# One PSUM bank for the normalised tile and one for the attention's results, in the second attention of a two-block layer

## The chip, the cores and the metric

The kernel runs on one core of one Trainium2 chip. The metric is the device time of one execution in microseconds. A core has TensorE (PE in the profile), VectorE (DVE), ScalarE (ACT), GpSimd (POOL) and SyncE (SP), each with a queue of its own that runs in order; they meet only through semaphores. SBUF is the working memory and PSUM the eight banks (128 partitions x 512 float32) into which TensorE writes.

## The reference

The input x has 4 x 1024 rows of 256 numbers, the context 4 x 77 rows. Four additions to x follow each other: a cross attention of one head, a feed-forward layer with a shift along the rows, a second cross attention of 16 heads, and a quantised gated feed-forward layer.

```python
x = x + _L0_xattn_ref(_layernorm(x), ctx_1024, mask_BxS2_bk0, ...)
x = x + _L0_ffn_ref(_layernorm(x), ...)
x = x + _L1_xattn_ref(_layernorm(x), ctx_1024, ctx_1024, mask_Bx1x1xS2_ff0, ...)
x = x + _L1_ffn_ref(_layernorm(x), ...)

def _L1_xattn_ref(query, key, value, mask, Wq, Wk, Wv, Wo):
    q, k, v = (_split_heads(a) for a in (query @ Wq, key @ Wk, value @ Wv))   # 16 heads of 64
    scores = einsum('bhqd,bhkd->bhqk', q, k) / sqrt(64) + mask
    return (softmax(scores) @ v, heads joined) @ Wo
```

The change is in the third addition, the second attention. The `...` stand for weights.

## The kernel before, in words

x stays in SBUF as NT = 32 tiles of 128 rows (`tile(s)`). A first stage runs the first attention and the first feed-forward layer tile by tile, and folds the second attention's weights with the context: `G1` (queries' weights times keys, so that scores are one product of the normalised x) and `VW1` (values times output weights). Then comes the second attention, `step3(s)` for s = 0 to 36, written out once for each engine; each engine runs its own list in that order, and several tiles are under way at once:

- ScalarE normalises tile s+2: it writes `xn3` in float32 (L995), waits for itself, and copies its upper half to `x16` in float16 (L1000). VectorE writes the rest, xn3 - x16, as the second half of x16 (`low_of_x`, L1351). SyncE transposes x16 to `xT3` with a DMA (L587, `transpose_x`), once the earlier step's scores are done.
- TensorE computes the scores of tile s in three groups of heads (5, 5, 6), into banks 3*(s%2)+q, that is 0 to 5 in turn. Each group is six matmuls and a mask matmul (`mask3`).
- VectorE takes the largest of the first group (`largest(0)`, L1372). ScalarE's exponentials of these five heads follow head by head from it (L952, then L958). VectorE then takes the largest of the other groups, subtracts them (`shift`, L1382), sums (`sums`, L1390) what ScalarE exponentiates (L967), and computes the reciprocals (L1398), which end its step. Of the next tile nothing can be exponentiated before they are done.
- GpSimd scales the probabilities of tile s-1 (`scale_probs`, L720, 770 and 462 columns), then computes the power that gives the reciprocal deviations of tiles s+2 and s-3 (L749, which waits for VectorE's L1449), then the low halves of the probabilities (`low`, L729). ScalarE writes the high halves (`high`, L978). SyncE transposes both with DMAs (L596, L601) to `aT`.
- TensorE computes the results of tile i = s-2 behind the scores of tile s: 20 matmuls with the high half of aT, then, behind a wait of its own, 10 with the low half, all 128x256, into bank 6 + i%2.
- VectorE adds the results of tile j = s-3 to x (L1427), then takes statistics of tile s+2 (for L995) and of tile j for the last layer (L1199, L1204, L1444, L1449). Before the change the order of its step is: largest(0) of tile s, low_of_x of tile s+1, the add of tile s-3, the statistics.

In steps 3, 5 and 7 VectorE first takes the scales of the last layer's weights (`row_scales`: L1334, L1336, and L1340, which waits for ScalarE's integer weights, L934 and on); in step 9 it spreads scales (L1346).

Who waits for what around the change: TensorE's results of tile i wait until `x_after_attn3` counts i-1, that is for the add of tile i-2, the last that read the same bank. ScalarE's L995 waits until low_of_x of the tile before is done (`x16_ready`). GpSimd can't read PSUM and doesn't touch xn3.

The buffers touched are declared here:

```python
xn3 = wk(D)                                   # SBUF, 256 columns of work
o_ = banks[6 + i % 2][:, 0:D]                 # TensorE, tile i = s - 2
```

Of the kernel before, what the change touches and what calls it, by code (L numbers as in the profile page):

```python
# [12 lines left out]
ALU = mybir.AluOpType  # L13
# [19 lines left out]
def two_block_kernel(nc, x, ctx_in, keep_mask, add_mask, Wq0, bq0, Wk0, bk0, Wv0, bv0, Wo0, bo0,  # L33
                     W_r, W_k, W_v, mu_r, mu_k, Wq1, Wk1, Wv1, Wo1, clip_x, clip_down,
                     w_gate, w_up, w_down, out):
    B, S, D = x.shape
# [41 lines left out]
    with ExitStack() as ctx:  # L78
# [56 lines left out]
        def col(name, n=1):  # L135
            cols[name] = small[:, at[0]:at[0] + n]
            at[0] += n
            return cols[name]
# [41 lines left out]
        unscale = col("unscale", 2)  # L180
# [10 lines left out]
        banks = [ctx.enter_context(nc.psum_tensor(f"bank{i}", [P, 512], F32)) for i in range(8)]  # L191
# [4 lines left out]
        def wk(n, reset=None):  # L196
            if reset is not None:
                used[0] = reset
            r = work[:, used[0]:used[0] + n]
            used[0] += n  # L200
            assert used[0] <= 8704, used[0]
            return r
# [91 lines left out]
        P16 = [wk(NJ * P).bitcast(F16).rearrange("p (l k) -> p l k", l=2) for _ in range(2)]  # L294
        aT = [wk(NJ * P).bitcast(F16).rearrange("p (j t) -> p j t", t=P) for _ in range(2)]
        assert used[0] >= block1_end
        xn3 = wk(D)
        x16 = wk(D).bitcast(F16).rearrange("p (l c) -> p l c", l=2)
        xT3 = [wk(D).bitcast(F16).rearrange("p (j t) -> p j t", t=P) for _ in range(2)]

# [49 lines left out]
        def wait(eng, s, v):  # L350

            if not isinstance(v, int) or v > 0:
                eng.wait_ge(s, v)
# [98 lines left out]
        def folds(u):  # L452

            return min(u, U_LAST)
# [7 lines left out]
        def all_vw_landed(eng):  # L462
            for j in range(NJ - RING, NJ):
                eng.wait_ge(*vw_landed(j))
# [9 lines left out]
        def is_tile(t):  # L474
            return 0 <= t < NT

        def landed(name, t):

            return n3[f"{name}_{t % 2}"], 16 * (t // 2 + 1)

        def last_landed(half, part):
            return (n3[f"last_{half}"], 16) if part else landed(f"aT_{half}", NT - 1)
# [33 lines left out]
        def batch(s):  # L516
            return s // TB

        def tile(s):
            return x_sb[:, s, :]  # L520
# [545 lines left out]
        def _(dve):  # L1066
            v = nc.vector
# [281 lines left out]
            def low_of_x(t):  # L1349
                dve.wait_ge(n3["x16_high"], t + 1)  # L1350
                v.tensor_tensor(x16[:, 1, :], xn3, x16[:, 0, :], ALU.subtract).then_inc(n3["x16_ready"], 1)  # L1351

            def step3(s):
                n, j = n3, s - 3
# [12 lines left out]
                def largest(q):  # L1367
                    h0, nh = HG[q]
                    dve.wait_ge(n["scores3_done"], 3 * s + q + 1)
                    if q == 0:  # L1370
                        wait(dve, n["max3_scaled"], s)
                    v.tensor_reduce(mx3[:, h0:h0 + nh] if q else nmx, banks[3 * (s % 2) + q][:, 0:nh * L]  # L1372
                                    .rearrange("p (h k) -> p h k", h=nh), AX.X, ALU.max, negate=q == 0)\
                        .then_inc(n["max3_ready"], 1)
# [25 lines left out]
                def last_part(part, low):  # L1400

                    h0, nh = HALVES[1 - part]
                    cols_ = slice(h0 * L, (h0 + nh) * L)
                    b = (NT - 1) % 2
                    if low:
                        dve.wait_ge(n["P16_high"], 2 * NT - 1 + part)
                        dve.wait_ge(*landed("aT_low", NT - 3))
                        v.tensor_tensor(P16[b][:, 1, cols_], es[b][:, cols_], P16[b][:, 0, cols_], ALU.subtract)\
                            .then_inc(n["last_lows"], 1)
                    else:  # L1410
                        heads = es[b][:, cols_].rearrange("p (h k) -> p h k", h=nh)
                        v.tensor_tensor(heads, heads, rec3s[:, h0:h0 + nh].unsqueeze(2).to_broadcast([P, nh, L]), ALU.mult)\  # L1412
                            .then_inc(n["last_probs3"], 1)

                if s == NT:
                    dve.wait_ge(n["rec3_ready"], NT)
                    dve.wait_ge(n["probs3_ready"], 2 * (NT - 1))
                    v.tensor_scalar(rec3s, rec3, PROB_SCALE, None, ALU.mult).then_inc(n["last_rec3"], 1)  # L1418
                    dve.wait_ge(n["last_rec3"], 1)
                    last_part(0, False)  # L1420
                if is_tile(s):
                    largest(0)
                if is_tile(s + 1) and s != 0:
                    low_of_x(s + 1)
                if is_tile(j):
                    dve.wait_ge(n["attn3_out"], j + 1)
                    v.scalar_tensor_tensor(tile(j), banks[6 + j % 2][:, 0:D], unscale[:, 1:2], tile(j), ALU.mult, ALU.add)\  # L1427
                        .then_inc(n["x_after_attn3"], 1)
                if is_tile(s + 2):
                    stats(n, "ln3", s + 2, st3)  # L1430
                if is_tile(j):
# [37 lines left out]
            def first_norm3():  # L1469
                dve.wait_ge(n1["x_after_ffn0"], 2)  # L1470
                step3(-2)
# [4 lines left out]
            def second_norm3():  # L1476
                step3(-1)
                low_of_x(1)
# [6 lines left out]

            dve.wait_ge(n1["x_after_ffn0"], NT)
            steps3(step3)


            n = n4  # L1490
# [123 lines left out]
        def _(pe):  # L1614
            def mm(o_, l, r, start, stop):
                return nc.tensor.matmul(o_, l, r, start=start, stop=stop)  # L1616
# [160 lines left out]
            def step3(s):  # L1777
                n, i = n3, s - 2

                def scores(q):  # L1780
                    h0, nh = HG[q]
                    if q == 0:
                        wait(pe, n["exp3_heads"], s - 1)
                    else:
                        wait(pe, n["scores3_shifted"], 2 * (s - 2) + q)
                    o_ = banks[3 * (s % 2) + q][:, 0:nh * L]
                    for l, r in ((0, 0), (0, 1), (1, 0)):
                        for c in range(NC):
                            mm(o_, xT3[s % 2][:, l * NC + c, :], G1[r][:, batch(s), c, h0 * L:(h0 + nh) * L],
                               c == 0 and l + r == 0, False)  # L1790
                    mm(o_.rearrange("p (h k) -> p h k", h=nh), ones3[:, :],
                       mask3[:, batch(s):batch(s) + 1, :].to_broadcast([P, nh, L]), False, True)\
                        .then_inc(n["scores3_done"], 1)

                if is_tile(s):
                    pe.wait_ge(*landed("xT3_ready", s))
                    if s == 0:
                        pe.wait_ge(n1["relu_ready"], NT)
                    if s == 1:
                        pe.wait_ge(n1["fold_low"], 2 * folds(U_LAST))  # L1800
                    scores(0)
                    scores(1)
                    if s == 0:
                        pe.wait_ge(n1["y2_ready"], NT)
                    scores(2)
                if i == NT - 1:
                    wait(pe, n["x_after_attn3"], i - 1)
                    o_ = banks[6 + i % 2][:, 0:D]
                    for part, (j0, j1) in enumerate(LAST_CHUNKS):
                        pe.wait_ge(*last_landed("high", part))  # L1810
                        for jj in range(j0, j1):
                            for r in range(2):
                                mm(o_, aT[i % 2][:, jj, :], VW1[r][:, jj, batch(i), :], part + r == 0 and jj == j0, False)
                    for part, (j0, j1) in enumerate(LAST_CHUNKS):
                        pe.wait_ge(*last_landed("low", part))
                        for jj in range(j0, j1):
                            last = mm(o_, aT[i % 2][:, NJ + jj, :], VW1[0][:, jj, batch(i), :], False,
                                      part == 1 and jj == j1 - 1)
                    last.then_inc(n["attn3_out"], 1)
                elif is_tile(i):  # L1820
                    wait(pe, n["x_after_attn3"], i - 1)
                    if i == 0:
                        all_vw_landed(pe)
                    pe.wait_ge(*landed("aT_high", i))
                    o_ = banks[6 + i % 2][:, 0:D]
                    for jj in range(NJ):
                        for r in range(2):
                            mm(o_, aT[i % 2][:, jj, :], VW1[r][:, jj, batch(i), :], jj + r == 0, False)
                    pe.wait_ge(*landed("aT_low", i))
                    for jj in range(NJ):  # L1830
                        last = mm(o_, aT[i % 2][:, NJ + jj, :], VW1[0][:, jj, batch(i), :], False, jj == NJ - 1)
                    last.then_inc(n["attn3_out"], 1)

            steps3(step3)

            n = n4
# [99 lines left out]
```

## Time and profile before

| | |
|---|---|
| median of 3 runs | 557.0 us (556.02 to 558.12) |
| the profiled execution | 556.58 us, its span 554.8 us |
| busy: PE / PEld / DVE / ACT / POOL | 498.0 / 352.1 / 475.3 / 383.6 / 358.3 us |
| second attention, from its first scores to its last add | about 209 to 456 us |
| TensorE waiting for DMAs, 226 to 440 us | 10.8 us |

The span counts from the first to the last instruction of the profiled execution; its own time is 1.8 us longer. Busy time overlaps between engines. A row of the timeline gives the start, the duration, the engine and line, the operation with its operands, how many are merged, and in brackets how long the engine was idle before it and what released it. The matmuls of TensorE all have one line, L1616.

### The profile page before, as it was taken

How to read it: one execution, taken by the hardware profiler on the slowest of the kernel's cores; microseconds unless marked ns; L12 is line 12 of the kernel's file. 1: busy time of each engine (PE TensorE's matmuls, PEld its weight loads, DVE VectorE, ACT ScalarE, POOL GpSimd, SP SyncE). 2: the span in 40 equal slices, each digit the busy share in tenths (PEclk: the TensorE clock that was granted, in tenths of full speed). 3: DMA queues.
4: the chain of work that ended last, by engine and by line, in shares of the span. 5: the costliest groups of instructions: out<-in, count | busy, mean ns of one | idle time of the engine just before them, and what ended most of it. 6: DMA issues, size and time to landing. Idle time of an engine off the chain costs nothing.

```text
span 554.8 us, 11176 instructions
## 1 busy us (share of the span) xinstructions
PE 498.0 (90%) x3192; PEld 352.1 (63%) x3192; DVE 475.3 (86%) x1363; ACT 383.6 (69%) x1027; POOL 358.3 (65%) x490
## 2 busy tenths in 40 slices
PE   7988999999999977997998999999999956999395
PEld 5765777777787753665665666776767742333283
DVE  3888888999999968899998988998988855999695
ACT  2354455555656647699897888888988824999590
POOL 1024445555555554798888898998998942999230
PEclk9999999999999998999999999999999996999699
DMA  7940202022031255656688676566765541332398
GB/s 260 368 147 2 29 11 40 2 38 40 17 63 38 40 167 96 115 106 119 148 170 131 101 115 110 100 118 102 119 115 112 105 96 41 92 89 45 113 341 276
DMA packets 153157, 60.14 MB, mean 108 GB/s; under 512 B 136008, under 2 KB 148873, under 8 KB 153097
## 3 DMA queue, kind: packets, MB, share of 16 engines
q1 hardware_dynamic: 149189, 50.34, 43.2%
q0 software_dynamic: 3600, 8.91, 4.8%
q8 instruction: 26, 0.43, 0.3%
q14 instruction: 34, 0.28, 0.2%
q10 hardware_dynamic: 308, 0.18, 0.1%
HBM read 12.88 MB, written 4.19 MB: 31 GB/s over the span
## 4 chain that ended last, share of the span: by engine, by line
DVE 17%; POOL 11%; PE 10%; DMA 9%; ACT 5%; issue 5%; SPq 1%; DVEq 0%; POOLq 0%; ACTq 0%
PE bank L1616 10%; DMA work<-work 9%; POOL work L729 5%; DVE small L1532 3%; DVE small L1372 3%; POOL work L720 2%; ACT work L1062 2%; DVE arena L1527 2%; DVE work L1382 2%; POOL small L749 2%; DVE work L1351 1%; DVE small L1199 1%; ACT xn L934 1%; DVE x_sb L1427 1%; DVE work L1508 1%
## 5 line engine op out<-in xcount | busy, mean ns | idle before, releaser
L1616 PE MATMUL bank<-arena,work 128*128 128x256 f16 (+2 forms) x1536 | 225.3, 299 | 19.3 <-DMA work<-work 19.1
L1616 PEld LDWEIGHTS bank<-arena,work 128*128 128x128 f16 x1536 | 149.5, 98 | 81.0 <-DMA work<-work 17.0
L1616 PE MATMUL bank<-work 128*128 128x128 f32 (+3 forms) x704 | 124.6, 324 | 2.0 <-POOL work L688 2.0
L1616 PEld LDWEIGHTS bank<-work 128*128 128x128 f32 (+1 forms) x704 | 99.2, 192 | 10.3 <-POOL work L688 3.4
L729 POOL TENSOR_TENSOR work<-work 128x770 f16<-128x770 f32 (+1 forms) x62 | 82.9, 1358 | 0.4 <-ACT work L978 0.4
L720 POOL TENSOR_TENSOR work<-work,small 128x770 f32<-128x770 f32 (+1 forms) x63 | 79.9, 1288 | 2.8 <-DVE small L1418 0.2
L1372 DVE TENSOR_REDUCE small<-bank 128x5 f32<-128x385 f32 (+1 forms) x96 | 55.0, 573 | 11.7 <-PE bank L1616 11.4
L958 ACT ACTIVATE work<-bank,small 128x77 f32<-128x77 f32 x160 | 64.3, 415 | 1.1
L1199 DVE BATCH_NORM_STATS2 small<-x_sb 128x6 f32<-128x256 f32 x128 | 51.1, 416 | 1.7 <-DVE x_sb L1427 0.5
L967 ACT ACTIVATE work<-work,small 128x385 f32<-128x385 f32 x64 | 41.7, 651 | 9.3 <-DVE work L1382 9.0
L978 ACT ACTIVATE work<-work 128x770 f16<-128x770 f32 (+1 forms) x64 | 46.0, 719 | 2.1 <-DVE work L1412 1.4
L712 POOL TENSOR_TENSOR x_sb<-x_sb,sdrow 128x256 f32<-128x256 f32 x32 | 23.3, 728 | 32.7 <-DVE sdrow L1259 32.7
L1382 DVE TENSOR_TENSOR work<-bank,small 128x385 f32<-128x385 f32 x64 | 38.4, 600 | 6.4
L696 POOL TENSOR_TENSOR small<-small 128x2 f32<-128x2 f32 (+1 forms) x34 | 23.2, 682 | 28.7 <-DVE small L1303 25.8
L749 POOL TENSOR_TENSOR small<-small 128x2 f32<-128x2 f32 (+1 forms) x37 | 25.3, 684 | 24.6 <-DVE small L1449 20.8
L1390 DVE TENSOR_REDUCE small<-work 128x5 f32<-128x385 f32 x64 | 37.7, 589 | 1.6 <-ACT work L967 1.6
L1239 DVE SCALAR_TENSOR_TENSOR work<-work,small 128x128 f32<-128x128 f32 x128 | 36.6, 345 | 2.0 <-POOL work L682 1.4
L1616 PE MATMUL bank<-mask,ones 128*128 128x385 bf16 (+1 forms) x96 | 33.1, 345 | 0.0
L1616 PE MATMUL bank<-work,wuT 128*128 128x512 bf16 x96 | 30.0, 396 | 2.6 <-DVE arena L1527 2.6
L958 ACT ACTIVATION_READ_ACCUMULATOR work<-bank,small 128x1 f32 x160 | 32.2, 202 | 0.0
L1532 DVE TENSOR_REDUCE small<-arena 128x1 f32<-128x512 f32 x48 | 30.2, 677 | 2.1 <-POOL arena L790 1.8
L1616 PE MATMUL bank<-wdT,work 128*128 128x256 bf16 x192 | 24.6, 291 | 7.7 <-DMA work<-work 5.5
(181 smaller groups left out, 924.6 us busy)
## 6 DMA issues: line engine op xcount, KB each, us to landing
work<-work POOLq DMA_DIRECT2D x15, 384.0 KB, 4.1
out_x<-x_sb SPq DMA_DIRECT2D x7, 512.0 KB, 4.2
x_sb<-in_x SPq DMA_DIRECT2D x3, 1024.0 KB, 13.1
work<-work POOLq DMA_DIRECT2D x7, 256.0 KB, 2.3
work<-work SPq DMA_TRANSPOSE x105, 3.4
xn<-xn POOLq DMA_DIRECT2D x3, 384.0 KB, 2.8
arena<-in_L_xattn_Wk SPq DMA_DIRECT2D x1, 1024.0 KB, 9.8
arena<-in_L_xattn_Wq SPq DMA_DIRECT2D x1, 1024.0 KB, 12.2
```

The source lines that it names most:

```text
L720: nc.gpsimd.tensor_tensor(part, part, rec3s[:, h0:h0 + nh].unsqueeze(2).to_broadcast([P, nh, L]), ALU.mult).then_inc(n["probs3_ready"], 1)
L729: nc.gpsimd.tensor_tensor(P16[i % 2][:, 1, cols_], es[i % 2][:, cols_], P16[i % 2][:, 0, cols_], ALU.subtract).then_inc(n["P16_ready"], 1)
L958: last = nc.scalar.activation(es[s % 2][:, h * L:(h + 1) * L], banks[3 * (s % 2)][:, h * L:(h + 1) * L], ACT.Exp, scale=unscale[:, 0:1], b ...
L967: nc.scalar.activation(part, part, ACT.Exp, scale=unscale[:, 0:1]).then_inc(n["exp3_done"], 1)
L978: nc.scalar.activation(P16[i % 2][:, 0, cols_], es[i % 2][:, cols_], ACT.Copy).then_inc(n["P16_high"], 1)
L1199: v.bn_stats(st, tile(i)).then_inc(n[tag + "_stats"], 1)
L1239: last = v.scalar_tensor_tensor(dst[:, c, :], dx[:, c, :], mu[:, c:c + 1], xT2[:, c, 0:P], ALU.mult, ALU.add)
L1372: v.tensor_reduce(mx3[:, h0:h0 + nh] if q else nmx, banks[3 * (s % 2) + q][:, 0:nh * L] .rearrange("p (h k) -> p h k", h=nh), AX.X, ALU.ma ...
L1382: v.tensor_tensor(es[s % 2][:, h0 * L:(h0 + nh) * L].rearrange("p (h k) -> p h k", h=nh), banks[3 * (s % 2) + q][:, 0:nh * L].rearrange("p ...
L1390: v.tensor_reduce(sum3[:, h0:h0 + nh], es[s % 2][:, h0 * L:(h0 + nh) * L] .rearrange("p (h k) -> p h k", h=nh), AX.X, ALU.add).then_inc(n[ ...
L1532: v.tensor_reduce(hmxv[:, g, m:m + 1], hT[:, m, bass.ds(g * GW, GW)], AX.X, ALU.max, apply_absolute_value=True).then_inc(n["hmax_ready"], 1)
L1616: return nc.tensor.matmul(o_, l, r, start=start, stop=stop)
```

## The change

xn3, which ScalarE writes and ScalarE and VectorE read, moves from SBUF to PSUM bank 7. The results of every tile go to bank 6. TensorE therefore waits, before the results of tile i, for the add of tile i-1 in place of i-2. VectorE's add of tile s-3 moves to the front of its step, ahead of largest(0) and low_of_x. The number of instructions stays the same on every engine.

```diff
-        xn3 = wk(D)
+        xn3, attn3 = banks[7][:, 0:D], banks[6][:, 0:D]
...
+                if is_tile(j):
+                    dve.wait_ge(n["attn3_out"], j + 1)
+                    v.scalar_tensor_tensor(tile(j), attn3, unscale[:, 1:2], tile(j), ALU.mult, ALU.add)\
+                        .then_inc(n["x_after_attn3"], 1)
                 if is_tile(s):
                     largest(0)
                 if is_tile(s + 1) and s != 0:
                     low_of_x(s + 1)
-                if is_tile(j):
-                    dve.wait_ge(n["attn3_out"], j + 1)
-                    v.scalar_tensor_tensor(tile(j), banks[6 + j % 2][:, 0:D], unscale[:, 1:2], tile(j), ALU.mult, ALU.add)\
-                        .then_inc(n["x_after_attn3"], 1)
...
                 if i == NT - 1:
-                    wait(pe, n["x_after_attn3"], i - 1)
-                    o_ = banks[6 + i % 2][:, 0:D]
+                    wait(pe, n["x_after_attn3"], i)
+                    o_ = attn3
...
                 elif is_tile(i):
-                    wait(pe, n["x_after_attn3"], i - 1)
+                    wait(pe, n["x_after_attn3"], i)
...
-                    o_ = banks[6 + i % 2][:, 0:D]
+                    o_ = attn3
```

## Rows read from the trace of the kernel before

**Rows 1.** The windows view: one row a stretch, busy us of each engine.
```profile
226.00:300.00 74.00, 66.17 (x482) 46.37 (x481) 67.28 (x168) 63.93 (x183) 62.36 (x79) 1.00 0.68 131
300.00:440.00 140.00, 137.04 (x998) 96.85 (x997) 124.73 (x329) 120.91 (x350) 129.80 (x155) 1.00 0.65 111
```

**Rows 2.** The timeline, TensorE: start us, us, engine, line, operation, operands, count.
```profile
360.32 0.33 PE L1616 MATMUL bank<-mask,ones 128*128 128x385 bf16 x1
...
363.00 4.42 PE L1616 MATMUL bank<-arena,work 128*128 128x256 f16 x36
...
367.26 0.33 PE L1616 MATMUL bank<-mask,ones 128*128 128x385 bf16 x1
```

**Rows 3.** The list of waits, 226 to 440 us: us in total, times, longest.
```profile
PE bank L1616 <- DMA work<-work: 10.8, 13, 1.7
```

**Rows 4.** The list of waits, 300 to 440 us.
```profile
POOL small L749 <- DVE small L1449: 4.9, 5, 1.0
...
PE bank L1616 <- DMA work<-work: 3.0, 6, 0.8
```

**Rows 5.** The timeline: TensorE's late blocks; in brackets the idle time and its releaser.
```profile
344.36 2.25 PE L1616 MATMUL bank<-arena,work 128*128 128x256 f16 x16 [0.76 <-DMA work<-work]
...
379.65 2.25 PE L1616 MATMUL bank<-arena,work 128*128 128x256 f16 x16 [0.43 <-DMA work<-work]
...
382.10 0.56 DVE L1372 TENSOR_REDUCE small<-bank 128x5 f32<-128x385 f32 x1 [0.99 <-PE bank L1616]
...
385.59 0.72 POOL L749 TENSOR_TENSOR small<-small 128x2 f32<-128x2 f32 x1 [0.98 <-DVE small L1449]
...
415.17 2.25 PE L1616 MATMUL bank<-arena,work 128*128 128x256 f16 x16 [0.57 <-DMA work<-work]
```

**Rows 6.** The timeline, GpSimd: two L720 pairs, one lap apart.
```profile
396.78 2.40 POOL L720 TENSOR_TENSOR work<-work,small 128x770 f32<-128x770 f32 x2
...
403.52 2.59 POOL L720 TENSOR_TENSOR work<-work,small 128x770 f32<-128x770 f32 x2
```

**Rows 7.** L1351: the run at 382.58, and all 32: ns least/median/most.
```profile
382.58 1.22 DVE L1351 TENSOR_TENSOR work<-work 128x256 f16<-128x256 f32 x1
...
L1351 DVE TENSOR_TENSOR work<-work x32: 406/417/1637, 204.0 to 432.0; 128x256 f16<-128x256 f32 x32
```

**Rows 8.** The timeline, ScalarE and VectorE in the step shown for TensorE.
```profile
365.59 0.68 ACT L967 ACTIVATE work<-work,small 128x462 f32<-128x462 f32 x1 [0.17 <-DVE work L1382]
...
366.98 0.25 DVE L1398 RECIPROCAL small<-small 128x16 f32<-128x16 f32 x1
...
367.62 0.56 DVE L1372 TENSOR_REDUCE small<-bank 128x5 f32<-128x385 f32 x1 [0.39 <-PE bank L1616]
```

**Rows 9.** The timeline, early steps.
```profile
223.96 1.64 DVE L1351 TENSOR_TENSOR work<-work 128x256 f16<-128x256 f32 x1
...
248.12 3.44 PE L1616 MATMUL bank<-arena,work 128*128 128x256 f16 x30
...
248.68 0.19 DVE L1340 RECIPROCAL small<-su 128x6 f32<-128x6 f32 x1 [0.53 <-ACT xn L934]
...
252.16 1.15 PE L1616 MATMUL bank<-arena,work 128*128 128x385 f16 x6 [0.60 <-DMA work<-work]
```

**Rows 10.** The chain of work, 226 to 300 us: shares by line; a piece (start, us).
```profile
by line: DVE small L1372 13.5%; DMA work<-work 11.2%; DVE work L1382 9.8%; issue 7.9%; POOL work L729 7.1%; ACT xn L934 6.6%; DVE small L1199 5.2%; DVE work L1351 4.9%; DVE small L1390 4.6%; DVE x_sb L1427 3.2%; POOL work L720 3.0%; DVE sg 
...
280.04 1.50 DVE work L1351
```

**Rows 11.** The timeline, tail.
```profile
450.47 0.48 DVE L1427 SCALAR_TENSOR_TENSOR x_sb<-bank,small,x_sb 128x256 f32<-128x256 f32 x1 [1.06 <-PE bank L1616]
...
452.91 2.79 PE L1616 MATMUL bank<-arena,work 128*128 128x256 f16 x24 [1.82 <-DMA work<-work]
```

**Rows 12.** ScalarE copying from SBUF (L1000) and from PSUM (L906): ns least/median/most.
```profile
L1000 ACT ACTIVATE work<-work x32: 416/418/420, 201.4 to 430.8; 128x256 f16<-128x256 f32 x32
...
L906 ACT ACTIVATE work<-bank x32: 383/385/387, 37.0 to 203.6; 128x256 f32<-128x256 f32 x32
```


## The prediction

> **What bounds the kernel now.** I first asked, stretch by stretch, who is busy (the windows view). From 226 to 300 us, where the weight scales of the last feed-forward layer share the engines, TensorE is busy 66.17 of 74.00 us; from 300 to 440 us 137.04 of 140.00, at a granted clock of 1.00 [rows 1]. So the later part of the second attention is nearly TensorE's own work, and I looked at one of its steps in order of time. The same mask matmul starts at 360.32 and at 367.26, with the matmuls of one tile between them and no idle time shown [rows 2]: 6.94 us a step is a floor that nothing in this change moves (the same matmuls are issued). What can be won is only what lies above that floor: the list of waits has 10.8 us of TensorE waiting for a DMA between 226 and 440, 3.0 of it (six waits) after 300, so 7.8 before [rows 3, 4].
>
> Next, why those DMAs are late. Three of the six late waits (0.76, 0.43, 0.57) lie inside an attention block: ten matmuls in, where the low halves of the transposed probabilities (aT_low) begin [rows 5]. GpSimd writes these (L729) and SyncE transposes them. GpSimd's own lap, from one L720 to the next, takes 6.74 us when undisturbed (396.78 to 403.52) [rows 6], less than TensorE's 6.94. What puts it behind is in the chain of waits around 380 to 386: TensorE resumes late at 379.65; VectorE's largest(0) starts late at 382.10; `low_of_x` (L1351) then takes 1.22 us in place of its usual 0.42; the statistics behind it are late, and GpSimd's L749 starts at 385.59 after 0.98 us idle, waiting for VectorE's L1449 [rows 5, 7]. Then GpSimd is behind, and some steps later its transposes are late again. A small wait thus feeds the next one. GpSimd waited 4.9 us in this way after 300, in five steps [rows 4].
>
> **L1351 has two prices.** It reads xn3 and x16, both SBUF, and takes 406 ns at least, 417 in the median and 1,637 at most [rows 7]. The long ones fall together with GpSimd's L720. The reverse shows too: L720's pair reads 2.40 us at 396.78 and 2.59 at 403.52 [rows 6], so a low_of_x just before it costs GpSimd 0.2. The Trainium skill ("SBUF — State Buffer", Who interferes with whom) says that a VectorE instruction with two SBUF inputs and a GpSimd instruction that reads SBUF exclude each other for their whole length, and that one with at most one SBUF input doesn't contend outside the 2-port modes; the trace agrees with the first half (1.22 against 0.42), and no row here can test the second for L1351.
>
> **Part 1: xn3 in bank 7.** With one operand in PSUM, L1351 should lose both prices. Its undisturbed price is bounded below by its shortest run, 0.41, above by L1427, also 256 elements with one operand in PSUM and a longer operation: 0.48 [rows 7, 11]. I take 0.42. If the blocking stays it is 1.64 [rows 9]. ScalarE now writes xn3 to PSUM; no row has ScalarE writing PSUM, so I bound it by the present cost, give or take the difference of the read: copying 256 elements takes it 418 ns from SBUF (L1000) and 385 from PSUM (L906) [rows 12]. That is -0.03 for the read and -0.05 to +0.05 for the write; I take -0.05 for both, on an engine that in a steady step waits for VectorE. (The Trainium skill, "ScalarE: Activation LUTs", Step-by-step, calls ScalarE's write to PSUM the faster one; by it the pair would win a little more; that hangs on no row.) The guards on xn3 stay, and no other code uses bank 7 in this stage.
>
> **Part 2: the add first.** In a steady step VectorE ends L1398 at 366.98 + 0.25 = 367.23 and its next largest(0) starts at 367.62, with 0.39 idle for TensorE [rows 8]. The add (L1427, 0.48 long, about 0.42 from its start to that of the next) fits this gap but for 0.03: largest(0) doesn't move by a measurable amount, and the add no longer stands between low_of_x and the statistics. So in a step where TensorE is late, L1449 comes 0.42 earlier for the add and 0.8 (1.22 - 0.42) for low_of_x, 1.2 together, more than the 0.98 that GpSimd waited [rows 5]: a late TensorE no longer pushes GpSimd. Its lap is then always about 6.74, 0.2 under TensorE's.
>
> Is the step then bound by VectorE and ScalarE? Their loop runs largest(0), ScalarE's exponentials, sums, reciprocal, and back: 6.94 - 0.39 = 6.55 at most now. The add enters it with 0.42, but L967 at 365.59 waits 0.17 for a VectorE that, behind largest(0), has one job less [rows 8], so that goes: 6.55 + 0.42 - 0.17 = 6.80. That leaves 0.14 under 6.94. Thin, but under.
>
> **Part 3: one bank for the results.** TensorE may begin the attention block of tile s-2 only after the add of tile s-3. In a steady step the block starts at 363.00 [rows 2]; the add now ends at about 367.23 - 6.94 + 0.48 = 360.8, so 2.2 us of score matmuls cover it. In the tail the add of tile 30 runs 450.47 to 450.95, and TensorE's next piece behind its first six matmuls (36 of their kind take 4.42 [rows 2], so 0.7) was waiting for a DMA until 452.91 [rows 11]: covered. The cover is missing where VectorE has extra work ahead of the add, steps 3, 5 and 7. At step 5 the block started at 248.12, while the reciprocal of the weight scales ends at 248.68 + 0.19 = 248.87 [rows 9]; the add ends near 249.35, and TensorE waits 1.2. Behind that block it now idles 0.60 for x's transpose (252.16) [rows 9], and further DMA waits follow (7.8 us before 300), which take most of the rest.
> The rule against this part is in the Trainium skill ("Perfetto Trace Analysis", Matmuls): rotate independent groups through banks, so that emptying one overlaps the next. By it each step would pay the add; what that comes to is rival C.
>
> **The sum.** After 300: three waits in the blocks, 0.76 + 0.43 + 0.57 = 1.8, go; of the other three (3.0 - 1.8 = 1.2), whose DMAs hang on low_of_x or on ScalarE, I count two thirds, 0.8. Together -2.6. Before 300: at step 2, L1351 took 1.64 [rows 9], 1.2 too long, on VectorE's path into the weight scales; half gets through, -0.6, as ScalarE becomes the later one. Another, 1.50 long in the chain at 280.04 [rows 10], is 1.1 too long: -1.1. Against that, the chain of 226 to 300 runs mostly through VectorE (L1372 13.5%, L1382 9.8%) [rows 10]: in the early steps 3, 4 and 6 largest(0) doesn't wait for TensorE, so with the add in front the exponentials and their transpose start later by 0.42 less 0.17, 0.25 each, +0.75; and +0.1 is left of the wait at step 5. Together -0.85. Sum: -3.45. The profiled execution took 556.58 us (span 554.8 and 1.8 around it); it becomes 553.1. The median of the runs shown is 0.4 above the profiled one, so I forecast **553.5**.
>
> **Rivals.**
> A. Same: the DMAs are late by themselves. Transposes would land when they do now whatever GpSimd does, so the blocks keep 1.8 us of waits and the early costs (+0.85) meet the early gains (-1.7) and 0.8 of the others: -1.65, 555.4. For it: each of TensorE's waits ends with a DMA [rows 5], and these share SyncE's queue with two other transposes a step. Against: GpSimd's five waits and TensorE's three stand in the same steps.
> B. More: the early part unwinds as well. Of the 7.8 us before 300 the steps that hang on GpSimd give another 3: 550.5. Against: weight scales and ScalarE's integer weights stay.
> C. The bank rule. If the add were never covered, 32 x 0.48 = 15.4 us: 572.4. Against: the cover of 2.2 us.
> D. Slower: the add in front of the exponentials. Their loop decides from the point at which it exceeds 6.94: it needs only 0.14 more, for instance a VectorE or ScalarE access to bank 7 that costs that much on the path or an L967 that keeps its 0.17. At 6.80 + 0.17 + 0.1 = 7.07 it costs 0.13 x 26 steps = 3.4; with the early costs in full (6 x 0.42 + 1.2 = 3.7) less the early gains (1.7) and nothing won after 300: +5.4, 562.4; without the 0.1, 6.97 gives 0.8 + 2.0 = +2.8, 559.8.
> E. The change doesn't do what it says: L1351 still blocks with its one SBUF operand. Then the gain is the add's 0.42 a late step alone, against the early costs: about 557.
>
> **How the numbers follow.** Forecast 0.50, with a range of its own of 552 to 555; A 0.22; B 0.10; C 0.02; D 0.10; E 0.06. About 0.5%, 2.8 us, is what a measurement of this kernel can tell from no change. Faster by over that means under 554.2: 0.45 of the forecast's 0.50, all of B and a little of A, 0.58. Slower means over 559.8: C, most of D, 0.10. The rest 0.32. The range runs from 550.5 (B) to 557.4 (A and E), which leaves out C, D and the outer part of B.
>
> **What the profile after would show.** Right: L1351's longest run under 0.6 us; L720's pair near 2.40 in every step; L749 waiting for L1449 hardly at all after 300; TensorE's DMA waits after 300 at 0.4 instead of 3.0; the mask matmul still every 6.94 us; an attention block at step 5 that waits for VectorE's x_sb about 1 us. Wrong: largest(0) with no idle before it in steady steps (D); attention blocks after 300 waiting for L1427 (C); L1351 still over 1 us (E); DMA waits unchanged while GpSimd's are gone (A). The whole would be off also if the low clock granted after this stage fell on other work of the next.

## The result, and the profile after

The changed kernel takes **551.94 us** in the median of 5 runs (551.16 to 554.44), the kernel before 556.02 in the 5 runs beside it (554.34 to 558.12): ratio 0.9939, 95% interval 0.9911 to 0.9966, so 4.1 us faster (1.9 to 4.9). Forecast were 553.5 and a gain of 3.5.

The windows view after, columns as in [rows 1]:

```profile
226.00:300.00 74.00, 68.11 (x480) 46.45 (x479) 66.76 (x172) 62.94 (x189) 63.84 (x79) 0.98 0.75 134
300.00:440.00 140.00, 139.37 (x1021) 99.21 (x1019) 123.53 (x335) 119.20 (x359) 129.77 (x160) 1.00 0.65 115
```

In the later stretch TensorE has 0.6 us left to win, where it had 3.0. One step of it, the timeline, which answers to [rows 2, 6, 8]:

```profile
359.32 0.39 DVE L1423 SCALAR_TENSOR_TENSOR x_sb<-bank,small,x_sb 128x256 f32<-128x256 f32 x1
359.71 0.33 PE L1616 MATMUL bank<-mask,ones 128*128 128x385 bf16 x1
...
360.08 0.56 DVE L1372 TENSOR_REDUCE small<-bank 128x5 f32<-128x385 f32 x1 [0.36 <-PE bank L1616]
360.09 2.39 POOL L720 TENSOR_TENSOR work<-work,small 128x770 f32<-128x770 f32 x2
360.55 0.41 DVE L1351 TENSOR_TENSOR work<-bank,work 128x256 f16<-128x256 f32 x1
...
362.39 4.42 PE L1616 MATMUL bank<-arena,work 128*128 128x256 f16 x36
...
363.92 2.67 POOL L729 TENSOR_TENSOR work<-work 128x770 f16<-128x770 f32 x2 [0.16 <-ACT work L978]
...
366.65 0.33 PE L1616 MATMUL bank<-mask,ones 128*128 128x385 bf16 x1
```

The floor is where it was: the mask matmul comes every 6.94 us. The add (now L1423) ends at 359.71, 2.7 us before the attention block that needs its bank. L1351 starts in the middle of L720 and still takes 0.41; L720's pair takes 2.39. That is the change at work, and it holds for all tiles (the view of one line: ns least/median/most; it answers to [rows 7, 12]):

```profile
L1351 DVE TENSOR_TENSOR work<-bank,work x32: 406/414/424, 207.9 to 430.8; 128x256 f16<-128x256 f32 x32
...
L1000 ACT ACTIVATE work<-bank x32: 384/384/385, 205.2 to 429.1; 128x256 f16<-128x256 f32 x32
...
L995 ACT ACTIVATE bank<-x_sb,small x32: 550/568/572, 204.6 to 428.5; 128x256 f32<-128x256 f32 x32
```

The waits from 300 to 440 us after, which answer to [rows 4]:

```profile
POOL work L729 <- ACT work L978: 4.0, 20, 0.6
POOL small L749 <- DVE small L1449: 1.3, 3, 0.6
...
PE bank L1616 <- DMA work<-work: 0.6, 2, 0.5
```

TensorE waits 0.6 us for DMAs instead of 3.0, GpSimd 1.3 for the statistics instead of 4.9. A wait of 4.0 that was not there has come (GpSimd for ScalarE's L978, once a step, 0.2 each): GpSimd has become early, and no wait of TensorE has grown by it.

**Where in the stage the time was won** can be read from VectorE's reciprocals (L1398), which end its step in both kernels. (The add is no mark for this, since the change itself moves it within the step.) Steps 0, 11 and 31 in the timeline before:

```profile
216.65 0.25 DVE L1398 RECIPROCAL small<-small 128x16 f32<-128x16 f32 x1
...
302.24 0.25 DVE L1398 RECIPROCAL small<-small 128x16 f32<-128x16 f32 x1
...
444.73 0.25 DVE L1398 RECIPROCAL small<-small 128x16 f32<-128x16 f32 x1
```

and after:

```profile
219.97 0.25 DVE L1398 RECIPROCAL small<-small 128x16 f32<-128x16 f32 x1
...
303.11 0.25 DVE L1398 RECIPROCAL small<-small 128x16 f32<-128x16 f32 x1
...
443.25 0.25 DVE L1398 RECIPROCAL small<-small 128x16 f32<-128x16 f32 x1
```

From step 0 to step 11, 85.59 became 83.14 (-2.45), from there to step 31, 142.49 became 140.14 (-2.35). These are single executions: experiments 2 and 6 below, which take the same time as the changed kernel, have 83.82 and 84.76 in the first stretch and 140.61 and 139.41 in the second, so each part is known to about 1 us. The span of the profiled execution is only 2.2 shorter (552.6 against 554.8), because it reached step 0's reciprocals 3.3 later. It was late already at its first L1000, 205.2 against 201.4 [rows 12], behind a part that the change doesn't touch but for one write of xn3. Behind step 31 it took 0.7 less.

In its tail the granted clock was 0.51 for a while (the windows view after); in the kernel before that stretch had 1.00:

```profile
446.80:450.20 3.40, 3.40 (x19) 2.35 (x17) 1.20 (x2) 0.60 (x1) 0.90 (x2) 0.51 1.01 94
```

The block of tile 30 thus took 5.10 us, where it took 3.44 in executions of nearly the same kernel (below). Little of these 1.7 us reached the end of the stage: from the last reciprocals to the last add it took 11.58 here, and 10.97 and 11.20 in experiments 2 and 6.

### The profile page after: what moved, and what is told of

Read it like the earlier page. It is cut to its first block and busy times, and to the rows that moved or that the text cites. A ratio compares the mean times of both kernels' runs of the same rounds, so it can differ in the third digit from the quotient of the medians.

```text
span 552.6 us, 11177 instructions
## 1 busy us (share of the span) xinstructions
PE 499.6 (90%) x3192; PEld 353.4 (64%) x3192; DVE 469.2 (85%) x1363; ACT 376.9 (68%) x1027; POOL 355.2 (64%) x490
## 5 line engine op out<-in xcount | busy, mean ns | idle before, releaser
L729 POOL TENSOR_TENSOR work<-work 128x770 f16<-128x770 f32 (+1 forms) x62 | 82.9, 1359 | 5.6 <-ACT work L978 5.6
L720 POOL TENSOR_TENSOR work<-work,small 128x770 f32<-128x770 f32 (+1 forms) x63 | 76.1, 1230 | 2.7
L1372 DVE TENSOR_REDUCE small<-bank 128x5 f32<-128x385 f32 (+1 forms) x96 | 55.5, 578 | 10.8 <-PE bank L1616 10.4
L978 ACT ACTIVATE work<-work 128x770 f16<-128x770 f32 (+1 forms) x64 | 46.2, 722 | 2.2 <-DVE work L1412 1.5
L967 ACT ACTIVATE work<-work,small 128x385 f32<-128x385 f32 x64 | 41.7, 652 | 0.6 <-DVE work L1382 0.5
L952 ACT ACTIVATE small<-small 128x5 f32<-128x5 f32 x32 | 9.5, 298 | 33.2 <-DVE small L1372 33.2
```

Source lines behind the costliest of these rows:

```text
L720: nc.gpsimd.tensor_tensor(part, part, rec3s[:, h0:h0 + nh].unsqueeze(2).to_broadcast([P, nh, L]), ALU.mult).then_inc(n["probs3_ready"], 1)
L729: nc.gpsimd.tensor_tensor(P16[i % 2][:, 1, cols_], es[i % 2][:, cols_], P16[i % 2][:, 0, cols_], ALU.subtract).then_inc(n["P16_ready"], 1)
L967: nc.scalar.activation(part, part, ACT.Exp, scale=unscale[:, 0:1]).then_inc(n["exp3_done"], 1)
L978: nc.scalar.activation(P16[i % 2][:, 0, cols_], es[i % 2][:, cols_], ACT.Copy).then_inc(n["P16_high"], 1)
```

## The experiments

The theory at the start was the prediction's: low_of_x blocked by GpSimd, and the add between it and the statistics, push GpSimd late; the move to PSUM takes the first away, the new order the second. The rivals were the bank rule, the longer loop, and DMAs that are late by themselves. Ratios are to the kernel before, which took 555.4 to 555.8 in the medians beside these runs (17 to 23 runs each); an experiment has 5 or 6 runs where no number is given.

**1. The changed kernel with xn3 in SBUF again.**

```diff
-        xn3, attn3 = banks[7][:, 0:D], banks[6][:, 0:D]
+        xn3, attn3 = wk(D), banks[6][:, 0:D]
```

> The changed kernel with one part undone: xn3 is back in SBUF; the single bank and the early add stay. If the gain of 4.1 us comes from low_of_x no longer excluding GpSimd's L720 (theory P), it is mostly lost: L1351's longest run again over 1 us, L720's pair up to 2.59 us, GpSimd waiting for L1449 more often than three times after 300 us, time 554.5 to 556. If the gain comes from the add's new place (theory O), the time stays at 551.5 to 552.5 while L1351 is long.

Measured: 562.82, ratio 1.0133 (1.0108 to 1.0157): outside every expectation. The view of its L1351:

```profile
L1351 DVE TENSOR_TENSOR work<-work x32: 408/1590/1603, 205.7 to 438.9; 128x256 f16<-128x256 f32 x32
```

The long low_of_x, an exception before, is now the rule: the median is 1,590 ns.

**2. The changed kernel with the add in its old place**, behind largest(0) and low_of_x.

```diff
-                if is_tile(j):
-                    dve.wait_ge(n["attn3_out"], j + 1)
-                    v.scalar_tensor_tensor(tile(j), attn3, ...
                 if is_tile(s):
                     largest(0)
                 if is_tile(s + 1) and s != 0:
                     low_of_x(s + 1)
+                if is_tile(j):
+                    dve.wait_ge(n["attn3_out"], j + 1)
+                    v.scalar_tensor_tensor(tile(j), attn3, ...
```

> The changed kernel with the add back in its old place, behind largest(0) and low_of_x; xn3 in PSUM, one bank. Theory P: L1351 stays near 0.41 us and most of the gain stays, 552 to 553.5; L967 waits 0.17 us for VectorE again, and TensorE waits up to 1 us more for the add in steps 3, 5 and 7. Theory O: back to 555 to 556.

Measured: 552.23, ratio 0.9941 (0.9920 to 0.9961), the time of the full change. Its waits, 300 to 440 us:

```profile
POOL small L749 <- DVE small L1449: 4.9, 18, 1.2
ACT work L967 <- DVE work L1382: 3.2, 19, 0.2
PE bank L1616 <- DMA work<-work: 1.0, 2, 0.9
```

GpSimd does wait as much as before (4.9), in 18 pieces in place of five, and TensorE hardly notices (1.0). For the add it waits 3.0 before 300, and the time shows nothing of it. The new place takes waits off ScalarE and GpSimd; to the time it is worth nothing.

**3. The kernel before with the add first, nothing else** (SBUF, two banks): the edit of experiment 2 the other way round.

> The kernel before with only the add moved to the front of VectorE's step; two banks for the results, xn3 in SBUF. Theory P: 555 to 556.5 (0.42 us less in each late step, 0.25 us more in the early ones), L1351 up to 1.6 us. Theory O: 551.5 to 552.5. Against the same kernel with one bank (the run before last but one of this set) it shows what the second bank is worth: by my steps 0.5 to 1.2 us, in steps 3, 5 and 7 alone.

Measured: 563.02, ratio 1.0131 (1.0110 to 1.0153), outside both expectations. The same two instructions in the timeline of the kernel before,

```profile
368.10 0.42 DVE L1351 TENSOR_TENSOR work<-work 128x256 f16<-128x256 f32 x1
...
368.17 2.59 POOL L720 TENSOR_TENSOR work<-work,small 128x770 f32<-128x770 f32 x2
```

and in this experiment's:

```profile
363.08 0.25 DVE L1398 RECIPROCAL small<-small 128x16 f32<-128x16 f32 x1
...
363.85 2.57 POOL L720 TENSOR_TENSOR work<-work,small 128x770 f32<-128x770 f32 x2
...
364.02 1.58 DVE L1351 TENSOR_TENSOR work<-work 128x256 f16<-128x256 f32 x1
...
367.01 0.72 POOL L749 TENSOR_TENSOR small<-small 128x2 f32<-128x2 f32 x1 [0.59 <-DVE small L1449]
...
370.62 0.25 DVE L1398 RECIPROCAL small<-small 128x16 f32<-128x16 f32 x1
```

Before, low_of_x started first by 0.07 us, and GpSimd paid 0.19 (2.59 for 2.40). Here GpSimd starts first by 0.17, and VectorE pays 1.17 (1.58 for 0.41); GpSimd's pair takes 2.57 all the same, since low_of_x gets in ahead of its second instruction. Then it does not recover: a step now takes VectorE 370.62 - 363.08 = 7.54 us, so VectorE is the bound, and the next step finds the same order again. All 32 of them:

```profile
L1351 DVE TENSOR_TENSOR work<-work x32: 409/1580/1598, 206.4 to 439.4; 128x256 f16<-128x256 f32 x32
```

**4. The kernel before with one bank, nothing else.**

```diff
-                    wait(pe, n["x_after_attn3"], i - 1)
-                    o_ = banks[6 + i % 2][:, 0:D]
+                    wait(pe, n["x_after_attn3"], i)
+                    o_ = attn3
```

> The kernel before with one bank for the results and nothing else: the add in its old place, xn3 in SBUF. By my steps the score matmuls cover the add (it ends 1.0 us ahead of the attention block in a steady step: 361.49 + 0.48 against 363.00), so only the steps with weight scales pay: +0.5 to +2.5 us, 556.5 to 558.5, with TensorE waiting for VectorE's x_sb 2 to 5 us in all before 300 us. By the rule that the results' groups must rotate through banks (rival C) every step pays 0.48: 568 or more.

Measured: 555.56, ratio 1.0003 (0.9987 to 1.0019, 12 runs), less than the loss of 0.5 to 2.5 that was expected. The list of waits names 3.0 us of TensorE for the add from 226 to 300 us, three times, and DMA waits have become less by 4.2 (3.6; 7.8 before):

```profile
PE bank L1616 <- DMA work<-work: 3.6, 3, 1.6
PE bank L1616 <- DVE x_sb L1427: 3.0, 3, 1.9
```

Experiments 1, 2 and 4 and the change itself make a square, all with one bank:

| ratio | add last | add first |
|---|---|---|
| xn3 in SBUF | 1.0003 | 1.0133 |
| xn3 in PSUM | 0.9941 | 0.9939 |

The move to PSUM is worth 0.62% (3.4 us) with the old order and 1.94% (10.8 us) with the new. The new order alone costs 1.30% (7.2 us) with xn3 in SBUF, and nothing with it in PSUM.

**5 and 6. Is it the exclusion, or something else that SBUF or PSUM brings?** Both keep the whole change and put one addition of 8 columns ahead of low_of_x: in 5 with two SBUF operands, in 6 with one of them in PSUM.

```diff
+        extra_out = wk(8)
...
+                v.tensor_tensor(extra_out[:, :], ident[:, 0:8], ident[:, 8:16], ALU.add)
                 v.tensor_tensor(x16[:, 1, :], xn3, x16[:, 0, :], ALU.subtract).then_inc(n3["x16_ready"], 1)
```

In 6 the first operand is `xn3[:, 0:8]`.

> The changed kernel plus one tiny VectorE operation ahead of each low_of_x: 8 columns, both inputs in SBUF. It moves next to no data. If two SBUF inputs exclude GpSimd's L720 (theory P), this one will run up to 1.4 us in the steps where L720 is under way, the rest of VectorE's step comes as late as in the kernel before, and at least half of the gain is lost: 553.5 to 555.5. If low_of_x was slow for its own size or place (rival), the tiny one takes under 0.2 us always and the time stays within 0.7 us of the changed kernel.

> The control: the same tiny operation with its first input in PSUM bank 7 and the second in SBUF. Theory P: it never waits for GpSimd, about 0.2 us in every run, and the time is 551.5 to 552.5. If any extra operation there costs as much (rival), it is as slow as the run with both inputs in SBUF.

Measured: 5 takes 563.79, ratio 1.0137 (1.0114 to 1.0160), 8 us beyond its expectation; 6 takes 551.98, ratio 0.9934 (0.9911 to 0.9957). The added instruction (L1352) and low_of_x (L1353), in 5:

```profile
L1352 DVE TENSOR_TENSOR work<-ident x32: 150/1276/1348, 205.8 to 442.2; 128x8 f32<-128x8 f32 x32
...
L1353 DVE TENSOR_TENSOR work<-bank,work x32: 409/411/418, 205.9 to 443.4; 128x256 f16<-128x256 f32 x32
```

and in 6:

```profile
L1352 DVE TENSOR_TENSOR work<-bank,ident x32: 148/155/166, 205.3 to 428.4; 128x8 f32<-128x8 f32 x32
```

This pair is the proof. Eight columns that share no data with GpSimd's work take 155 ns, or 1,276 when both operands are in SBUF; low_of_x behind it is short in both. One such instruction takes the whole gain away (and 7.6 us more), while ScalarE's cheaper write to the bank is in place. So the exclusion is the cause, and the two queues meet over SBUF too, not only through semaphores. What the cheaper write adds wasn't tried by itself. It saves ScalarE 0.053 a tile, 1.7 us in 32 tiles at the very most, and in a steady step of the changed kernel ScalarE waits for VectorE anyway (the timeline after), so it is argued, not shown, that none of it reaches the time:

```profile
360.67 0.30 ACT L952 ACTIVATE small<-small 128x5 f32<-128x5 f32 x1 [0.86 <-DVE small L1372]
```

**7. The covers that part 3 lacked.** The changed kernel with the add ahead of the weight scales in steps 3, 5, 7 and 9, and the last tile's results in bank 7, so that its block waits for no add.

```diff
+                if s in (3, 5, 7, 9):
+                    add_attn()
                 if s in (3, 5, 7):
                     row_scales((s - 3) // 2)
...
-                    wait(pe, n["x_after_attn3"], i)
-                    o_ = attn3
+                    o_ = banks[7][:, 0:D]
```

> The changed kernel with two edits: in steps 3, 5, 7 and 9 the add goes ahead of the weight scales, and the last tile's results go to bank 7 without a wait. Expected from rows of the profile after: TensorE's wait for the add at step 5 (0.69 us idle at 251.62) and in the tail (0.58 us idle at 451.35) go. The first is followed by DMA waits that take most of it, so -0.2 to -1.0 us: 551 to 551.8. If the early steps hang on ScalarE and the DMAs alone, the difference is within 0.3 us.

Measured: 552.47, ratio 0.9936 (0.9910 to 0.9961): nothing. TensorE's wait for the add is gone, and from 226 to 300 us it waits 6.4 us for DMAs, where the changed kernel waits 5.1 and 0.7 for the add.

**8 and 9. How near is the loop of VectorE and ScalarE to TensorE's 6.94?** The changed kernel with one, then two reductions of 256 columns ahead of largest(0) in the 22 steps from step 10 on.

```diff
+                if is_tile(s) and s > 9:
+                    v.tensor_reduce(extra_out[:, 0:1], tile(0), AX.X, ALU.max)
+                    v.tensor_reduce(extra_out[:, 1:2], tile(0), AX.X, ALU.max)
                 if is_tile(s):
                     largest(0)
```

(The second line only in the second of them.)

> The changed kernel with one more VectorE operation per step from step 10 on, in front of largest(0): a reduction of 256 columns, some 0.4 us long. It measures the margin of the loop over largest(0), exponentials, sums and reciprocal against TensorE's 6.94 us. VectorE is idle 0.37 us before largest(0) in a steady step of the changed kernel, so by that row the step grows by 0.0 to 0.05 us and the time by 0 to 1.5 us. By my prediction's margin of 0.14 us it would grow by some 0.26 us in each of 22 steps, +5.7 us.

> The changed kernel with two reductions of 256 columns (0.41 us from start to start each) ahead of largest(0) from step 10 on, 22 steps; the outputs are the same. Theory P (one of them used up the margin of 0.37 us of the loop of VectorE and ScalarE, so that the next lies on the path in full): 0.41 x 22 = 9.0 more than with one, 561 to 563, the mask matmul every 7.35 us in place of 6.94, and TensorE waiting for ScalarE or VectorE in each step. Rival Q (the loop has further slack, in ScalarE's pair or the statistics, that gives way first): 553 to 557.

Measured: one costs nothing that can be told, 552.74, ratio 0.9946 (0.9930 to 0.9962); two give 555.29, ratio 0.9994 (0.9978 to 1.0010), 2.6 more than one, where theory P had 9.0; it lies within the rival's 553 to 557. The timeline with two:

```profile
363.42 0.25 DVE L1399 RECIPROCAL small<-small 128x16 f32<-128x16 f32 x1
363.59 0.39 DVE L1424 SCALAR_TENSOR_TENSOR x_sb<-bank,small,x_sb 128x256 f32<-128x256 f32 x1
363.90 0.41 DVE L1427 TENSOR_REDUCE work<-x_sb 128x1 f32<-128x256 f32 x1
364.23 0.41 DVE L1428 TENSOR_REDUCE work<-x_sb 128x1 f32<-128x256 f32 x1
364.55 0.55 DVE L1373 TENSOR_REDUCE small<-bank 128x5 f32<-128x385 f32 x1
...
370.56 0.25 DVE L1399 RECIPROCAL small<-small 128x16 f32<-128x16 f32 x1
```

Here the loop is the bound: 370.56 - 363.42 = 7.14 a step, with no idle before largest(0) (L1373 in this kernel). From start to start each reduction costs 0.33, not the 0.41 of its record (records overlap), so the loop without the two (363.90 to 364.55, 0.65) is 7.14 - 0.65 = 6.49, and its margin under 6.94 is 0.45. With one, 0.12 remains, which is why one was free. Two cost 0.20 x 22 = 4.4 on paper and 2.6 in fact (555.29 - 552.74), probably since some steps are longer than 6.94 anyway: the 20 steps from 11 to 31 take 140.14 in the changed kernel, not 138.8.

**10. The kernel before, cured another way:** xn3 stays in SBUF, the add stays last, and low_of_x goes ahead of largest(0), so that it starts well before L720.

```diff
-                if is_tile(s):
-                    largest(0)
                 if is_tile(s + 1) and s != 0:
                     low_of_x(s + 1)
+                if is_tile(s):
+                    largest(0)
```

> The kernel before with one change: low_of_x(s + 1) is called ahead of largest(0). xn3 stays in SBUF, two banks, the add in its old place. Nothing is left out. Theory P (who starts first decides; the SBUF pair excludes, and there is nothing else to it): low_of_x then starts about 0.9 us before GpSimd's L720 instead of 0.07, since ScalarE's copy (L1000) ends at 367.22 and VectorE's L1398 at 367.23; it is never blocked in a steady step, its longest run after 300 us stays under 0.6, largest(0) starts 0.03 later at most, GpSimd isn't pushed: the time is that of the changed kernel, 551.5 to 553.5, though xn3 is in SBUF. Rival Q (low_of_x in front of largest(0) lengthens the loop of VectorE and ScalarE as the add did, or ScalarE's copy is late and holds up largest(0)): 556 to 562. Rival R (the PSUM move brings something besides the missing exclusion, for instance ScalarE's cheaper write): no better than the kernel before, 555 to 556.

Measured: 554.13, ratio 0.9974 (0.9956 to 0.9992, 12 runs), between theory P (551.5 to 553.5) and rival R (555 to 556). The timeline and the waits from 300 to 440 us:

```profile
360.44 0.52 DVE L1351 TENSOR_TENSOR work<-work 128x256 f16<-128x256 f32 x1
...
361.16 2.39 POOL L720 TENSOR_TENSOR work<-work,small 128x770 f32<-128x770 f32 x2
```

```profile
POOL small L749 <- DVE small L1449: 1.5, 3, 0.6
PE bank L1616 <- DMA work<-work: 0.9, 2, 0.5
```

After 300 us this is the profile of the changed kernel (1.3 and 0.6 there), with both operands in SBUF: who starts first decides, as the theory says. (Its 0.52 is 0.1 long: GpSimd's L729 before it is still running.) Before 300 it is not: TensorE waits 9.0 us for DMAs there against 5.1, and one low_of_x still takes 1.03. So 1.4 us of the 4 came by order alone; what keeps the other 2.7 before 300 wasn't found, and rival R isn't ruled out for that part.

## Why the prediction was right, point by point

- **The floor and the windows: right.** Nothing moved the 6.94, and the gain is what TensorE waited above it.
- **Part 1, right in kind and in its price.** L1351 424 ns at most (0.42 taken), the pair L720 2.39, ScalarE's pair 384 + 568 = 952 for 418 + 587 = 1,005, so -0.053 (-0.05 taken). The move is the whole gain (experiment 2), and experiments 5 and 6 show by what. The Trainium skill ("SBUF — State Buffer", Who interferes with whom) was weighed with one half untested, that a VectorE instruction with at most one SBUF input, outside the 2-port modes, doesn't contend: now the trace shows it (414 ns in the middle of an L720; 155 against 1,276 for eight columns). The section says too that the order of issue decides who blocks; the kernel before and experiment 3 show both orders.
- **Part 2, the step that failed.** "L1449 comes 0.42 earlier for the add", and the new order as half of the cure. With xn3 in PSUM the order is worth nothing (0.9939 and 0.9941), and without that it is harmful, since it brings low_of_x from 0.07 us before L720 to 0.17 behind it. That was to be had from the trace of before: the starts 368.10 and 368.17 were in it, and the prediction treated the collision as an accident of late steps, not as a race that low_of_x won by 0.07. The expectations of experiments 1, 3 and 5 missed by 7 to 8 us for the same reason. In this change it is the move to PSUM that makes the new order harmless.
- **The margin of the loop: mis-sized, on the safe side.** 0.14 was forecast, from 6.55 + 0.42 - 0.17. Measured: 6.49, margin 0.45. The add costs 0.31 from start to start (363.59 to 363.90 in experiment 9), not 0.42, and the timeline after still shows 0.36 idle before largest(0), with the add in front of it, as against 0.39 [rows 8]. L967 waits 0.2 us in all after 226, so the 0.17 a step is gone as forecast, and ScalarE's 0.05 with it. Rival D, with its chance of 0.10, needed a loop over 6.94 and was far from it.
- **Part 3: right that it is free** (1.0003), and rival C, which the Trainium skill's rule ("Perfetto Trace Analysis", Matmuls) stood behind, is refuted here: the bank is read out 2.7 us before it is wanted. At step 5 the wait was 0.69, where 1.2 was forecast:

```profile
251.62 4.43 PE L1616 MATMUL bank<-arena,work 128*128 128x256 f16 x36 [0.69 <-DVE x_sb L1423]
```

That it hides behind DMA waits is shown by experiment 7. In the tail the add was forecast to be covered by a DMA wait, and it was not always: here the last block waited 0.58 for the add and for no DMA behind it. The low clock had made the block before it late, and its data had landed by then (the timeline after, TensorE):

```profile
445.67 5.10 PE L1616 MATMUL bank<-arena,work 128*128 128x256 f16 x30 [2.65 <-DMA work<-work]
...
451.35 3.45 PE L1616 MATMUL bank<-arena,work 128*128 128x256 f16 x30 [0.58 <-DVE x_sb L1423]
```

In experiment 2, at full clock, the last block's first six matmuls waited 0.58 too, and the next 24 then 1.07 for a DMA, so there it was covered:

```profile
443.67 3.44 PE L1616 MATMUL bank<-arena,work 128*128 128x256 f16 x30 [2.68 <-DMA work<-work]
447.68 0.83 PE L1616 MATMUL bank<-arena,work 128*128 128x256 f16 x6 [0.58 <-DVE x_sb L1427]
449.58 2.79 PE L1616 MATMUL bank<-arena,work 128*128 128x256 f16 x24 [1.07 <-DMA work<-work]
```

- **The sum: right in total, and in part by luck.** After 300, -2.6 was forecast and -2.35 came (-1.9 and -3.1 in experiments 2 and 6); TensorE's busy time there grew by as much, from 137.04 to 139.37. Before 300, -0.85 was forecast and -2.45 came (-1.8 and -0.8 in those two), part of the way to rival B. A third long low_of_x there (0.81 at 295.98) was not counted, and the +0.75 that the add first was to cost didn't show: experiment 2, which hasn't got it, takes the same time. The gain came out 0.6 from the forecast, and part of that agreement is luck: the order, credited as half of the cure, gave nothing, and the move alone won what both together were to win. The time itself, 551.94, lies just under the forecast's own 552 to 555, as the kernel before ran at 556.0 here, not 557.0. How the early gain divides between the waits before 300 wasn't tried and stays open; so does why experiment 10 gets none of it.
- **Rivals A and E.** A, DMAs late by themselves, is out: TensorE's DMA waits after 300 fell from 3.0 to 0.6 with the same transposes issued. E, a low_of_x that still blocks, is out with its 424 ns at most.

## What to carry to other kernels

Where VectorE and GpSimd both work from SBUF, look at which of the two starts first in each step, and by how much; an instruction that wins by 0.07 us is one small edit away from waiting for most of a GpSimd instruction in every step. Here an instruction with two SBUF operands was cured by moving one of them to PSUM; test the two edits of such a change in all four combinations, since here the second was neutral with the first and cost 1.3% without it. And read the price of an instruction on a queue from start to start, not from its record.

## What the runs showed of the hardware

- The length of the VectorE instruction didn't show in what it waits for GpSimd's L720: 8 columns took up to 1.35 us, 256 columns 1.60 in experiment 1, against 0.155 and 0.41 undisturbed, so 1.2 us of waiting each.
- An undisturbed tensor_tensor of 256 columns takes 414 ns in the median with one operand in PSUM and 417 with both in SBUF, and one of 8 columns 155 ns: PSUM as a source costs VectorE nothing that shows. ScalarE is quicker with it on both sides: 384 for 418 reading, 568 for 587 writing.
- TensorE's granted clock went to 0.51, its lower level of 1.2 GHz, for 3.4 us in the tail of the profiled execution, after a wait of 2.65 us for a DMA; experiments 1, 4 and 8 had a block of 5.10 us in the tail too, experiments 2 and 6 one of 3.44, all behind a wait of 2.7 to 3.4 us for a DMA. What decides it was not looked into. The block gets 1.7 us longer, and the last add comes 0.4 to 0.6 later.
